# The scaling and shifting of a layer norm on ScalarE instead of VectorE

**Profiler page.** One profiled execution on the slowest core, in us unless ns is written; L12 is line 12 of the kernel. 1 busy time (PEld: TensorE's weight loads), 2 busy tenths in 40 slices (PEclk: granted clock), 3 DMA queues, 4 the chain that ended last, 5 costly groups with the idle time before them and its releaser, 6 DMA issues.

```text
span 1309.7 us, 23979 instructions
## 1 busy us (share of the span) xinstructions
PE 1066.9 (81%) x7988; PEld 459.0 (35%) x7988; DVE 915.7 (70%) x3561; ACT 749.5 (57%) x1363; POOL 188.9 (14%) x380
## 2 busy tenths in 40 slices
PE   3899999999989999865567575989888787888986
PEld 2422222222244556543233333444322222123444
DVE  3887777676265566698988988467788878855542
ACT  1126567676777776642323242568447776788773
POOL 2000000000011111123332322111100000001110
PEclk9669999999998898866667787999779989999998
DMA  9713121221220243511100010213321212102200
GB/s 232 263 34 96 53 75 39 72 68 42 65 74 19 89 134 112 170 58 57 35 23 17 9 49 9 76 58 113 97 82 49 82 33 64 60 26 77 78 9 17
DMA packets 82788, 92.16 MB, mean 70 GB/s; under 512 B 5676, under 2 KB 73451, under 8 KB 82411
## 3 DMA queue, kind: packets, MB, share of 16 engines
q1 hardware_dynamic: 79899, 86.86, 21.1%
q10 hardware_dynamic: 2768, 3.78, 1.4%
HBM read 55.94 MB, written 38.19 MB: 72 GB/s over the span
## 4 chain that ended last, share of the span: by engine, by line
PE 51%; DVE 27%; ACT 9%; issue 6%; POOL 4%; DMA 2%; SPq 1%; POOLq 0%; ACTq 0%; DVEq 0%
PE o_bank L482 14%; PE d_bank L396 6%; PE a_bank L457 4%; ACT P L771 4%; PE a_bank L443 3%; DVE V L1006 3%; PE d_bank L624 3%; DVE TK L1037 3%; DVE TK L1042 3%; DVE V L1027 2%; PE d_bank L492 2%; PE a_bank L414 2%; DVE V8B L1032 2%; DVE XN L1109 2%; DMA P<-in_ada 2%
## 5 line engine op out<-in xcount | busy, mean ns | idle before, releaser
L771 ACT ACTIVATE P<-a_bank 128x512 f32<-128x512 f32 (+1 forms) x832 | 446.9, 597 | 273.6 <-PE a_bank L451 87.1
L396 PE MATMUL d_bank<-KS,QS 64*128 64x512 bf16 x512 | 160.3, 425 | 48.8 <-DVE V L1006 27.4
L1003 DVE CUSTOM_DVE_ANT_0 JUNK<-d_bank,SHARE 128x512 bf16<-128x512 f32 x256 | 160.7, 686 | 36.1 <-PE d_bank L396 22.2
L1006 DVE TENSOR_REDUCE V<-d_bank 128x1 f32<-128x512 f32 x256 | 158.6, 682 | 30.9 <-PE d_bank L396 30.6
L482 PE MATMUL o_bank<-P,V 128*9 128x512 f32 (+1 forms) x1536 | 157.2, 508 | 16.4 <-ACT OTS L786 16.4
L1364 POOL CAST MP<-V 128x16 bf16<-128x16 f32 x112 | 34.5, 308 | 705.6 <-DVE V L1003 231.0
L1012 DVE TENSOR_REDUCE V<-d_bank 128x4 f32<-128x308 f32 x192 | 82.6, 471 | 59.9 <-PE d_bank L405 58.9
L443 PE MATMUL a_bank<-QS,KS 64*128 64x512 bf16 x512 | 122.1, 389 | 3.0 <-ACT RA L861 1.5
L779 ACT ACTIVATE MTS<-a_bank 128x512 bf16<-128x512 bf16 x112 | 67.3, 601 | 95.6 <-PE a_bank L414 95.5
L396 PEld LDWEIGHTS d_bank<-KS,QS 64*128 64x128 bf16 x512 | 37.9, 94 | 209.2 <-DVE V L1006 79.6
L414 PE MATMUL a_bank<-IDB,MP 128*128 128x128 bf16 x448 | 48.2, 236 | 58.1 <-POOL MP L1365 58.1
(11 more groups left out here) (151 smaller groups left out, 1690.6 us busy)
## 6 DMA issues: line engine op xcount, KB each, us to landing
QS<-q_scr SPq DMA_DIRECT2D x112, 256.0 KB, 3.2
q_scr<-PARTS SPq DMA_DIRECT2D x28, 384.0 KB, 2.5
KS<-k_scr SPq DMA_DIRECT2D x32, 256.0 KB, 3.3
q_scr<-PARTS SPq DMA_DIRECT2D x28, 256.0 KB, 3.0
KS<-kw_scr SPq DMA_DIRECT2D x16, 256.0 KB, 4.1
q_scr<-PARTS SPq DMA_DIRECT2D x28, 128.0 KB, 3.2
k_scr<-PARTS SPq DMA_DIRECT2D x8, 384.0 KB, 3.2
W<-in_wts SPq DMA_DIRECT2D x1, 2560.0 KB, 12.3
```

The costliest lines, as they stand in the source:

```text
L396: mm = pe.matmul(o[:, :], query_of(n, h)[:, qt * PT:qt * PT + PT], key_of(n, h), start=True, stop=True)
L771: act.activation(P[0:KP, i % 2, h, :], a_bank[t % 4][0:KP, :], ACT_EXP, scale=SCALE).then_inc(a_drained, 1)
L1003: mm = dve.tensor_tensor_reduce(JUNK[:, c % 2, :], ps[:, :], MASKN[:, qt, :], 1.0, LOW, ALU.add, ALU.max, o)
L1006: mm = dve.tensor_reduce(o, ps[:, :], AX.X, ALU.max)
```

**Starting point.**

- median of 3 runs: 1310.33 us
- profiled execution, span: 1311.46 us, 1309.7 us
- TensorE matmul busy: 1066.9 us (81%)
- VectorE busy: 915.7 us (70%)
- ScalarE busy: 749.5 us (57%)
- GpSimd busy: 188.9 us (14%)
- mean granted TensorE clock: 0.887 of full speed

**Computes.**

```python
m = x.mean(-1, keepdims=True)
v = ((x - m) ** 2).mean(-1, keepdims=True)
h = (x - m) * rsqrt(v + eps) * (1 + scale) + shift
q, k, v = heads(h @ w_qkv + b)      # 16 heads of 8; or q from h, k and v from 77 context rows
x = x + gate * (softmax(q @ k.T / sqrt(8)) @ v) @ w_out
```

**Modification.** The 4 instructions that write XN for a sample go to ScalarE, after its attention work of the same slot. They compute X times RSTD plus SHIFTED in place of (X minus mean) times RSTD. GpSimd makes SHIFTED, minus the mean times the inverse root, with two more instructions of 4 columns behind the inverse root, each linked to the one before by a semaphore. Two waits are added that guard the buffers of the statistics and of the inverse root.

```diff
             def normalise(p, s):                      # now in ScalarE's program
                 i = LN_NTH[p, s]
                 j = i % 2
-                dve.wait_ge(rstd_ready, i + 1)
+                act.wait_ge(rstd_ready, i + 1)
                 if i >= 2:
-                    dve.wait_ge(a_filled, A_OF[("xn",) + in_order(LN)[i - 2]] + 1)
+                    act.wait_ge(a_filled, A_OF[("xn",) + in_order(LN)[i - 2]] + 1)
                 for t in range(NT):
-                    mm = dve.tensor_scalar(XN[:, j, t, :], X[:, s, t, :], MV[:, j, t, 0:1], RSTD[:, j, t:t + 1],
-                                           ALU.subtract, ALU.mult)
+                    mm = act.activation(XN[:, j, t, :], X[:, s, t, :], ACT_ID, scale=RSTD[:, j, t:t + 1],
+                                        bias=SHIFTED[:, j, t:t + 1])
                 mm.then_inc(xn_ready, 1)
...
             def job(q):                               # ScalarE
                 for p, s in at(POST, q):
                     copy_on(p, s)
+                for p, s in at(LN, q - 1):
+                    normalise(p, s)
                 for p, s in at(LN, q - 3):
                     scaled(p, s)
...
             def stats(p, s):                          # VectorE
                 if p == 0:
                     dve.wait_ge(ld_x[s], 16)
+                since(dve, rstd_ready, LN_NTH[p, s] - 1)
...
             def job(q):                               # VectorE
                 for p, s in at(POST, q - 2):
                     post(p, s)
-                for p, s in at(LN, q - 1):
-                    normalise(p, s)
...
                 for p, s in at(LN, q):                # GpSimd
                     i = LN_NTH[p, s]
                     pool.wait_ge(stats_ready, i + 1)
+                    since(pool, rstd_ready, i)
                     since(pool, xn_ready, i - 1)
-                    inverse_root(MV[:, i % 2, :, 1], RSTD[:, i % 2, :], VE[:, 1, :], HALF[:, :], EPS[p]
-                                 ).then_inc(rstd_ready, 1)
+                    link(inverse_root(MV[:, i % 2, :, 1], RSTD[:, i % 2, :], VE[:, 1, :], HALF[:, :], EPS[p]))
+                    link(pool.tensor_tensor(VE[:, 2, :], MV[:, i % 2, :, 0], RSTD[:, i % 2, :], ALU.mult))
+                    pool.tensor_scalar(SHIFTED[:, i % 2, :], VE[:, 2, :], -1.0, None, ALU.mult).then_inc(rstd_ready, 1)
```

More of the change, by code:

```diff
@@ L277, in build @@
         RSTD = sb("RSTD", [PT, 2, NT])
+        SHIFTED = sb("SHIFTED", [PT, 2, NT])
         CSTAT = sb("CSTAT", [PT, NT, 6])
@@ L280, in build @@
         CRSTD = sb("CRSTD", [PT, NT])
-        VE = sb("VE", [PT, 2, NT])
+        VE = sb("VE", [PT, 3, NT])
         HALF = sb("HALF", [PT, NT])
@@ L820, in copy_on, with normalise @@
                     act.activation(OT_[:, j % 2, :], o[:, :], ACT.Copy).then_inc(a_drained, 1)
+            def normalise(p, s):
+                i = LN_NTH[p, s]
+                j = i % 2
+                act.wait_ge(rstd_ready, i + 1)
+                if i >= 2:
+                    act.wait_ge(a_filled, A_OF[("xn",) + in_order(LN)[i - 2]] + 1)
+                for t in range(NT):
+                    mm = act.activation(XN[:, j, t, :], X[:, s, t, :], ACT_ID, scale=RSTD[:, j, t:t + 1],
+                                        bias=SHIFTED[:, j, t:t + 1])
+                mm.then_inc(xn_ready, 1)
             def h_free(p, s):
@@ L1100, in stats @@
                 mm.then_inc(stats_ready, 1)
-            def normalise(p, s):
-                i = LN_NTH[p, s]
-                j = i % 2
-                dve.wait_ge(rstd_ready, i + 1)
-                if i >= 2:
-                    dve.wait_ge(a_filled, A_OF[("xn",) + in_order(LN)[i - 2]] + 1)
-                for t in range(NT):
-                    mm = dve.tensor_scalar(XN[:, j, t, :], X[:, s, t, :], MV[:, j, t, 0:1], RSTD[:, j, t:t + 1],
-                                           ALU.subtract, ALU.mult)
-                mm.then_inc(xn_ready, 1)
             def turn_by_rope(p, s, side):
```

**After the run.** Change in run time: +2.8%.

The changed kernel took 1345.44 us (median of 4 runs, 1344.7 to 1348.36) beside 1310.69 us of the kernel before (4 runs): ratio 1.0275, 95% interval 1.0236 to 1.0313. It is slower by some 35 us.

A forecast was written before the change was run, and what follows sets the result against it. No single bound: TensorE sets the pace from 130 to 410 us, then the path alternates between TensorE and VectorE around most norms. A 24 us gain less some 14 us coming back gave net -10 us: 1300 us, range 1278 to 1326.

The forecast's parts named there:

- VectorE's time: On VectorE, 45.8 us of normalising and a 25.7 us wait go: 71.5 us, 1.8 us for each of 40 norms.
- its stall: VectorE, in program order, waits 25.7 us for GpSimd's inverse root with other work behind it; the change removes this.
- 24 had been put down: About half of the norms (20), where VectorE's order is the path, gain some 1.2 us net each: -24 us.
- the single durations: ScalarE's instruction near 457 ns, a norm there up to 1.83 us against 1.13; GpSimd's two operations about 0.5 us with links.
- the term for what comes back: Some 14 us return through longer norm latency and through exponentials held up behind 73 us of new ScalarE work.
- about 1 us longer: A norm's latency grows about 1 us where it is the path, as before the up projection at 858 us and at the end.
- Half of the 40 norms: About 20 norms were counted as gaining, some 1.2 us net each, -24 us in the sum.
- where most layer norms fall: At 410 to 560 and 760 to 940 us, the path alternates between TensorE and VectorE, both free part of the time.
- The strongest way to a slower end: ScalarE blocks on the shift, delaying TensorE's exponentials: 1.8 us work, about 1 us waiting, some 20 norms, less gain: 1325 us.

**Why the prediction was wrong.**

A gain of 10 us was forecast, 1300 us in a range of 1278 to 1326. The kernel took 1345.44 us, 35 us more than before (ratio 1.0275, 1.0236 to 1.0313).

**The main cause** is that the change makes each layer norm's chain longer, from the statistics over the shift and the normalising to the scaling, and that in the plain cross attentions TensorE waits for that chain. Over the 24 norms that fall in or border on these attentions the chain grew by 46.4 us, 1.9 us each, and TensorE's wait for the normalised tokens (XN) rose from 27.3 to 38.9 us. With everything of the change in place but VectorE still doing the old work too, so that nothing is taken off VectorE, the kernel took 1365.49 us against 1312.99, 51 us more. The changed kernel gets some 15 us of that back through the freed VectorE, and the rest is the loss. It shows in the places too: 35.5 us were lost in the three plain cross attentions, while in the attention with the 16 best keys, where VectorE sets the pace, 4.5 us were won. That attention took 228.4 to 230.6 us in the three kernels in which VectorE does not normalise, and 234.2 to 237.1 us in the five in which it does.

**What lengthens the chain** was measured part by part in the kernel before. GpSimd's two small operations alone, 207 and 236 ns and 0.6 us with their links, cost 1.56% (about 20 us); taken out of the changed kernel they gave about the same back (1.0115 was left of 1.0275). ScalarE's work alone, 65.6 us on constant data with no wait for a norm, cost 1.02% (13 us). ScalarE's wait for the inverse root alone cost 1.26% (16 us). Together that is 3.84%, against 3.88% for all at once, each part with 0.4 to 0.7% to either side. The sum is partly luck: in the last cross attention the wait alone and the work alone cost nothing (90.9 and 91.0 us beside 91.0), GpSimd's operations 6.6 us, and the three together 13.5 us. The order on ScalarE plays a part, though the intervals just overlap: with the same work and ScalarE's normalising one slot later, behind the two copies, its wait fell from 74.4 to 33.9 us and the kernel took 1335.05 us against 1304.95, a ratio of 1.0183 (1.0102 to 1.0265) and not 1.0275 (1.0236 to 1.0313).

**Right: VectorE's time.** The forecast took 45.8 us of busy time off VectorE, and 41.8 us went. It took its stall away too, and the relief was worth some 15 us of time (8 to 21, estimated from the intervals of two runs) where 24 had been put down. What it did not bring shows as VectorE waiting for TensorE: 40 us more in front of the row maxima of the cross attentions and 27 us more in front of the reciprocal.

**Right: the single durations.** ScalarE's instruction was put at 457 ns and took 482; four in a row took 1.65 us, where 1.83 had been the bound. GpSimd's operations with their links were put at 0.5 us and took 0.6. The Trainium skill, ScalarE: Activation LUTs, section What ACT_TABLE_LOAD costs, gives 186 ns and 0.833 ns for each column, 93 ns more for each operand that is a pointer, and an overlap of 93 ns back to back; by it an estimate for 128 columns with scale and shift is 479 ns, and the trace agrees, with a median of 478 ns.

**Wrong: the term for what comes back.** The sum had "some 14 us" for longer latency and delayed exponentials together; with VectorE's relief taken away, the runs showed 51 us. Two parts of it were too small.

The first is the length. A norm was said to become "about 1 us longer", from GpSimd's 0.5 us and the up to 0.7 us by which ScalarE is the slower. Up to the end of the normalising that was right: over the 24 norms it came 27.9 us later, 1.2 us each. Behind it another 18.5 us were added, 0.8 us each, which the forecast did not have: TensorE began the transposes later (8.3 us), took longer for them (3.0 us), and the scaling followed them later (7.1 us). In one norm of the last cross attention, followed through both traces, ScalarE did the row-maximum copy, the output copy and two exponentials behind the normalising, where they had run beside it while VectorE normalised, and the scaling came 6.80 us after the statistics and not 4.61.

The second is the number. Half of the 40 norms were counted as gaining, and the latency was charged only where the norm itself stood on the chain, as before one up projection and at the end. The trace before already showed more. Its chain goes straight from the normalising to the transposes for 10 norms and to other work of VectorE for 14; TensorE had waited 27.3 us for XN, 13 times; and in the last cross attention its transposes began within 0.1 us of the end of each normalising. Also, the two stretches "where most layer norms fall" hold 16 of the 40.

**Wrong too: the slow side.** The strongest way to a slower end was said to be ScalarE, in order, blocking on the shift and delaying the exponentials that TensorE's value products need, at 1325 us. Its own terms give more: 1.8 us of work and about 1 us of waiting for each of 20 norms are 56 us; less the gain of 24 us that leaves 32 us, so 1342 us. That lies near the measured 1345.44 us, but by another wait. ScalarE did block, 74.4 us in front of the normalising; yet TensorE's weight loads for the value products waited 58.7 us for exponentials before and 56.4 after, and what grew was the wait for XN. GpSimd's part was left out of it. The wait alone (1325.61 us) and the work alone (1324.25 us) match the stated 1325 us by coincidence, as each is only one part.

**The clock adds to it.** The mean granted clock fell from 0.887 to 0.875 and TensorE was busy 17.5 us longer with the same matmuls; with 16.1 us more of idle time that makes up the 33.6 us by which the profiled run grew. The windows of the three plain cross attentions show where, in the kernel before (us, TensorE busy, then the other engines; PEclk is the third number from the end):

```profile
360.23:477.74 117.51, 103.95 (x917) 57.41 (x917) 70.56 (x212) 82.58 (x145) 18.01 (x46) 0.92 0.27 87
848.68:987.38 138.70, 119.72 (x858) 50.18 (x851) 100.42 (x253) 85.25 (x156) 18.98 (x47) 0.88 0.26 86
1192.04:1283.01 90.97, 81.68 (x733) 43.40 (x733) 46.61 (x147) 66.82 (x116) 11.96 (x34) 0.98 0.15 45
```

and in the changed kernel:

```profile
357.77:489.56 131.79, 108.23 (x920) 58.70 (x919) 63.15 (x184) 92.00 (x173) 20.51 (x60) 0.90 0.25 78
857.91:1004.43 146.52, 128.12 (x858) 51.84 (x851) 94.94 (x229) 94.11 (x181) 21.48 (x59) 0.83 0.25 82
1210.09:1314.47 104.38, 90.49 (x733) 46.54 (x733) 42.14 (x131) 73.06 (x132) 13.49 (x42) 0.89 0.13 38
```

Of the 35.5 us lost there, 21.5 us are TensorE being busy longer and 14.0 us TensorE standing idle. In one norm of the last cross attention, the windows of the eight up matmuls show it closely, first before, then after the change:

```profile
1221.20:1225.00 3.80, 3.80 (x14) 1.74 (x12) 0.78 (x3) 3.60 (x6) 0.00 (x0) 1.00 0.00 0
```

```profile
1245.50:1250.50 5.00, 4.93 (x10) 2.12 (x11) 0.45 (x2) 3.87 (x6) 0.00 (x0) 0.72 0.00 0
```

After a wait of 1.48 us for XN TensorE kept the full clock, of 2.4 GHz, and the eight took 3.70 us; after one of 2.60 us it was granted 0.72 on average, part of the time at 1.2 GHz, and they took 5.02 us. The Trainium skill, TensorE: Matmul & The Clock Gate, section Part 1: The HAM clock gate (the "warmup" mystery), describes such a gate that follows how busy the engine was; this row agrees. Over a whole attention it is less plain: in the fifth one, the middle row of each three, TensorE's idle time did not grow (19.0 and 18.4 us), and its clock fell all the same, from 0.88 to 0.83. That the longer norm chains lower the clock there too was not shown by itself.

**What to carry to other kernels.**

Before work moves to a less busy engine, look at what that engine does while the result is made: here ScalarE was free on average (57% busy) but had, in program order behind the new place, exactly the copies and exponentials that used to hide the norm. Look in the chain at what follows the instructions to be moved: where it is the same engine's other work, the move can gain, and where it is the engine that waits for their result, the move loses whatever it adds to the chain. Add up the chain of dependent steps and not only each engine's busy time, with two tiny operations counted in full: 0.6 us more for each norm cost about 20 us (11 to 29 by the interval). The Trainium skill, Perfetto Trace Analysis, section Optimizing Scalar/DVE Operations, says that such a shift to ScalarE may make sense if VectorE is saturated; at 70% busy it was not, and the only attention that gained was the one where it sets the pace.

**What was not expected of the hardware.**

- The parts of the change were additive in the whole (1.26, 1.02 and 1.56% alone, 3.88% together, each with some 0.5% to either side) and not in the last cross attention (wait and work nothing, GpSimd's operations 6.6 us, all together 13.5 us).
- More than half of the loss in the plain cross attentions, 21.5 of 35.5 us, is TensorE being busy longer with the same matmuls at a lower granted clock.
- The same kernel spreads with the granted clock: the kernel before, in one series of 13 runs, took 1301.23 us at a mean clock of 0.900 and 1316.07 us at 0.886.
- 65.6 us of added instructions on an engine that is 57% busy cost 13 us, and 16.6 us of busy time added to GpSimd, at 14%, cost some 20 us.
